# State-space layers: two drives and then two scans on VectorE, products behind pairs of drives, carried states copied by ScalarE

## The chip, the cores and the metric

One Trainium2 chip, all 8 of its cores, one launch. Every core computes the first stage on its own sequence; two cores share one of four sequences. The time of a run is that of its slowest core, in device microseconds.

## What is computed

The reference is four blocks in a row on x (4 x 512 x 256) with a context (4 x 64 x 192): a stack of four state-space (Mamba) layers, then three transformer blocks with self-attention, cross-attention and a feed-forward part. The change is in the first block alone:

```python
def mamba_block(x, ip_w, cw, cb, xp_w, dtp_w, dtp_b, A_log, Dp, op_w):
    xz = jnp.einsum('bsd,ed->bse', x, ip_w)
    xi, z = jnp.split(xz, 2, axis=-1)
    conv = causal depthwise convolution of xi, 4 taps, + cb
    xi = jax.nn.silu(conv)
    xdbl = jnp.einsum('bse,fe->bsf', xi, xp_w)
    dt, Bm, Cm = jnp.split(xdbl, [DR_, DR_ + DS_], axis=-1)
    dt = jax.nn.softplus(jnp.einsum('bsr,er->bse', dt, dtp_w) + dtp_b)
    A = -jnp.exp(A_log)
    dA = jnp.exp(dt[..., None] * A)
    dBu = dt[..., None] * Bm[:, :, None, :] * xi[..., None]
    # over the sequence: h = dA * h + dBu ; y = sum over the 16 states of h * C
    y = ys + xi * Dp
    y = y * jax.nn.silu(z)
    return jnp.einsum('bse,de->bsd', y, op_w)
# h = concat(silu(ctx @ w1) @ w2, x); four times h = h + mamba_block(rmsnorm(h)); rmsnorm(h)
```

## The kernel before

The sequence (576 tokens with the 64 of the context) is cut in 3 chunks of 192 tokens. A layer and a chunk make a window, n = 0 to 11, and a window has 16 slots, one for each state s of the scan; g = 16 n + s counts them through. 512 channels lie as 4 blocks of 128 partitions, so a tile of a slot has 128 x 768 elements (128 x 772 for the scan, with one column ahead of each block that holds the state carried in).

In a slot the work goes like this:

- SyncE loads b_c, the rows B and C of one state spread over 128 partitions, into one of 10 buffers (`load_state`). It waits until the product ten slots back is done. In SyncE's order the loads stand among the loads of weights and diagonals for the next layer.
- ScalarE makes `decays(n, s)`: four exponentials of 192 columns into PSUM, in one of 2 buffers, so it waits for the scan two slots back. At even s a small copy ahead of them sets the first columns of two drives, from the carried states or from zeros.
- VectorE makes `drive(n, s)` (steps_times_x times B, both from SBUF, into one of 4 buffers) and `scan(n, s)` (tensor_tensor_scan of decays, in PSUM, and drives, into one of 8 buffers of states).
- GpSimd multiplies the states by C (`states_times_c`, 6 buffers). It waits for the scan, and also for drive g + 2, which puts its start behind that drive. Each fourth slot, in chunks 0 and 1, it first copies the last column of four states into `states_between_chunks`.
- TensorE adds the product into Y in PSUM with an identity matrix (`add_up`, 4 matrix instructions), LAG slots behind.

VectorE's order is written out: in slot j first drive j + 1, then scan j; the drive of state 0 of the next window comes after scan 15, so that scans 14 and 15 of a window stand side by side and so do drives 0 and 1. At GATE_SLOT it multiplies Y of the window before by its gate, at DTX_SLOT, after the scan, it makes steps_times_x of the next window, and at NORM_SLOT, after the scan, it normalizes the window after the next.

The projections of the coming windows are laid into the slots by two tables. `ITEMS_AT` gives TensorE's items behind the add of a slot: ms (mean square), xi, cv (convolution), xp, dt, z, out. `READS_AT` gives ScalarE's reading of them, behind the decays of slot j + 2. They share 2 PSUM banks, so an item waits until the item two before it has been read. Reading cv takes a table load, four SiLU, the SiLU of the gates and a table load; reading dt takes a table load, four softplus and a table load. Windows -2 to 0 have tables of their own (`EARLY_ITEMS_AT`, `EARLY_READS_AT`), which the change leaves alone.

Of the kernel before, what the change touches and what calls it, by code (L numbers as in the profile page):

```python
# [38 lines left out]
KI = DI // P  # L39
# [64 lines left out]
class Banks:  # L104
# [31 lines left out]
    def when_taken(self, engine, use):  # L136
# [5 lines left out]

LAG = 2
KEEP = 4
KI2 = KI // 2
ITEMS_AT = {0: [("cv", 1, 0), ("cv", 1, 1)],
            1: [("xp", 1, 0)],
            4: [("dt", 1, 0), ("dt", 1, 1)],
            7: [("z", 1, 0)],
            8: [("z", 1, 1), ("out", -1, 0)],  # L150
            9: [("ms", 2, 0)],
            13: [("xi", 2, 0), ("xi", 2, 1)]}
READS_AT = {2: [("cv", 1, 0), ("cv", 1, 1)],
            3: [("xp", 1, 0)],
            6: [("dt", 1, 0), ("dt", 1, 1)],
            8: [("z", 1, 0)],
            9: [("z", 1, 1)],
            10: [("out", -1, 0), ("ms", 2, 0)],
            15: [("xi", 2, 0), ("xi", 2, 1)]}
FINAL_AT = 11  # L160
# [3 lines left out]
AHEAD = 2  # L164
SQUARE_SLOT = 9
RATES_SLOT = 14
FIRST_WINDOW = -2
# [62 lines left out]
def mamba_stack(nc, a, hT, IDENT, MEAN, ONE, EPSC, prefetch):  # L230
    ctx = ExitStack()
    with ctx:
# [93 lines left out]
        with nc.Block() as block:  # L326
# [227 lines left out]
            def _(act):  # L554
# [85 lines left out]
                def silu_z(n):  # L640
                    cols = KI * TM
                    work.when_taken(act, ("z", n, KI2 - 1))
                    act.activation(ZS[:, n % NZ, 0:cols], ZS[:, n % NZ, 0:cols], ACT.Silu).then_inc(s_zs, 1)

                def decays(n, s):

                    g, length = n * DS + s, TM
                    if s == 0:
# [3 lines left out]
                        act.wait_ge(s_zero, 4)  # L652
                    wait(act, s_scan, g - NDA + 1)
                    c = n % NCH
                    if g < NDA:
# [51 lines left out]
            @block.gpsimd  # L707
            def _(pool):
                pool.memset(XPAD[:, :, 0:PAD], 0.0).then_inc(s_zero, 1)
                pool.memset(ONE[:, :], 1.0).then_inc(s_zero, 1)  # L710
                pool.memset(EPSC[:, :], EPS).then_inc(s_zero, 1)
                pool.memset(HZ[:, :, :], 0.0).then_inc(s_zero, 1)
                pool.memset(ZD[:, :], 0.0).then_inc(s_zero, 1)
                for g in range(NU * DS):
                    n, length = g // DS, TM
                    pool.wait_ge(s_scan, g + 1)
                    pool.wait_ge(s_u, min(g + 3, NU * DS))
                    if n % NCH < NCH - 1 and g % KEEP == KEEP - 1:

                        last = g % NHB + 1  # L720
                        ends = H[:, last - KEEP:last, :].rearrange("p b (c t) -> p b c t", c=KI)[:, :, :, TM]
                        pool.tensor_copy(HP[:, g % DS - KEEP + 1:g % DS + 1, :], ends).then_inc(s_kept, 1)
                    wait(pool, s_y, g - NG + 1)
                    pool.tensor_tensor(blocks(G[:, g % NG, :], n), scanned(H[:, g % NHB, :], n)[:, :, 1:1 + length],  # L724
                                       BC[:, g % NBB, 1, 0:length].unsqueeze(1).broadcast_to([P, KI, length]),
                                       ALU.mult).then_inc(s_hc, 1)

            @block.vector
            def _(dve):
# [48 lines left out]
                def scan(n, s):  # L778
                    g, length = n * DS + s, TM
                    dve.wait_ge(s_u, g + 1)  # L780
                    dve.wait_ge(s_da, g + 1)
                    wait(dve, s_hc, (g - NHB) // KEEP * KEEP + KEEP)
                    w = KI * (1 + length)
# [12 lines left out]
                for n in range(FIRST_WINDOW, NU):  # L796
                    for j in range(DS):

                        if n >= 0:
                            if j + 1 < DS:  # L800
                                drive(n, j + 1)
                            if j == GATE_SLOT and n >= 1:
# [5 lines left out]
                        if j == EARLY_DTX.get(n, DTX_SLOT) and 0 <= n + 1 < NU:  # L808
                            drive_rows(n + 1)
                        if j == DS - 1 and 0 <= n + 1 < NU:  # L810
                            drive(n + 1, 0)
                        if n == NU - 1 and j == FINAL_AT + 2:
# [964 lines left out]
```

## Time and profile before

| what | us |
|---|---|
| median of 3 runs | 1328.05 |
| lowest and highest | 1326.13, 1346.96 |
| the profiled execution | 1324.69 |
| its span on the slowest core (core 7) | 1322.8 |
| spans of the eight cores | 1309.4 to 1322.8 |
| VectorE busy | 851.9 (64%) |
| ScalarE busy | 723.0 (55%) |
| GpSimd busy | 612.5 (46%) |
| TensorE busy | 1161.4 (88%) |

Shares over the whole span mix two stages: the state-space layers up to some 600 us, and the attention blocks behind them. Each is read by itself. A timeline gives start and duration of each instruction, or of several of one kind in a row (x2), and in brackets how long the engine had been idle before it and what ended the wait. On VectorE neighbouring instructions overlap by some 0.08 us, so distances are taken from start to start.

### The profile page before, as it was taken

The page shows a single profiled execution, that of the slowest core. Times are in us where ns is not written, and L with a number is a line of the kernel's source. Part 1 is how long each engine was busy: PE and PEld are TensorE (multiplying, and loading weights), DVE is VectorE, ACT ScalarE, POOL GpSimd, SP SyncE. Part 2 cuts the span into 40 slices and gives each one's busy share as a digit, 9 for nine tenths or more (in the row PEclk, how much of TensorE's full clock was granted, in tenths as well). Part 3 has the DMA queues.
Part 4 walks back from the last instruction along what each step waited for, and adds up shares of the span by engine and source line. Part 5 has one row for each costly group of instructions (what it writes and reads, how often), then busy time and mean ns, then how long its engine had stood idle before and what let it go on. Part 6 is the DMA issues. An engine that isn't in the chain of part 4 may idle for free.

```text
span 1322.8 us, 16450 instructions; the slowest of 8 cores (1309.4 to 1322.8 us)
## 1 busy us (share of the span) xinstructions
PE 1161.4 (88%) x5352; PEld 793.3 (60%) x5352; DVE 851.9 (64%) x1068; ACT 723.0 (55%) x1788; POOL 612.5 (46%) x418
## 2 busy tenths in 40 slices
PE   8779888899888888776899888889999999899887
PEld 7556666666666666444455477445656877345566
DVE  2989999999999999992466371145562622244242
ACT  4677877877877787762465533344452323344221
POOL 0545665665566566662698520056772200066110
PEclk9799999999999999987799899989999999989988
DMA  4254322533242122204100030200001310200000
GB/s 114 81 142 137 112 72 63 130 112 92 71 112 81 64 73 66 73 30 150 56 1 1 1 127 32 96 1 1 1 24 73 116 44 0 96 1 1 1 1 8
DMA packets 45508, 81.29 MB, mean 61 GB/s; under 512 B 12272, under 2 KB 40944, under 8 KB 43248
## 3 DMA queue, kind: packets, MB, share of 16 engines
q1 hardware_dynamic: 45424, 80.23, 19.6%
q8 instruction: 45, 0.74, 0.2%
q14 instruction: 39, 0.32, 0.1%
HBM read 78.35 MB, written 1.90 MB: 61 GB/s over the span
## 4 chain that ended last, share of the span: by engine, by line
PE 44%; DVE 4%; ACT 3%; issue 2%; POOL 1%; DMA 0%; SPq 0%; DVEq 0%; ACTq 0%
PE PS L1224 7%; PE PS L1233 6%; PE PS L1252 6%; PE PS L1307 4%; PE PS L1181 4%; PE PS L1315 3%; PE PS L1162 3%; PE PS L1156 3%; PE PS L1170 2%; PE PS L1202 2%; PE PS L1146 1%; PE PS L1189 1%; PE PS L1141 1%; PE PS L1293 1%; PE PS L1193 1%
## 5 line engine op out<-in xcount | busy, mean ns | idle before, releaser
L724 POOL TENSOR_TENSOR states_times_c<-states,b_c 128x768 f32<-128x768 f32 x192 | 333.2, 1738 | 234.0 <-DVE drives L774 182.7
L1115 POOL TENSOR_SCALAR probs<-probs,inverse_sums 128x512 f32<-128x512 f32 x160 | 247.7, 1562 | 275.3 <-DVE inverse_sums L1587 275.3
L784 DVE TENSOR_TENSOR_SCAN states<-decays,drives 128x772 f32<-128x772 f32 x192 | 335.5, 1752 | 17.1 <-issue 10.2
L531 PE MATMUL Y<-states_times_c,identity 128*128 128x512 f32 (+1 forms) x768 | 275.6, 499 | 34.2 <-POOL states_times_c L724 26.0
L665 ACT ACTIVATE decays<-steps,minus_a 128x192 f32<-128x192 f32 x768 | 277.2, 407 | 38.0 <-DVE states L784 37.6
L531 PEld LDWEIGHTS Y<-states_times_c,identity 128*128 128x128 f32 x768 | 142.6, 192 | 146.2 <-issue 100.0
L774 DVE TENSOR_TENSOR drives<-steps_times_x,b_c 128x768 f32<-128x768 f32 x192 | 204.3, 1068 | 6.8 <-DMA b_c<-bc_rows 6.8
L1427 ACT ACTIVATE probs<-PS,minus_max 128x512 f32<-128x512 f32 x160 | 110.0, 688 | 133.8 <-DVE minus_max L1581 133.8
L1581 DVE TENSOR_REDUCE minus_max<-PS 128x1 f32<-128x512 f32 x160 | 103.0, 686 | 55.4 <-PE PS L1224 55.4
L1233 PEld LDWEIGHTS PS<-identity,probs 128*128 128x128 f32 x640 | 73.9, 149 | 66.7 <-issue 40.4
L1224 PE MATMUL PS<-keys,queries 64*128 64x512 f32 (+1 forms) x320 | 97.9, 684 | 16.6 <-ACT probs L1427 15.7
L1233 PE MATMUL PS<-identity,probs 128*128 128x128 f32 x640 | 95.2, 295 | 1.1 <-POOL probs L1115 0.7
L1252 PE MATMUL PS<-probs_turned,value_rows 128*64 128x256 f32 (+1 forms) x640 | 87.6, 398 | 1.2 <-DVE attended L1601 1.2
L480 PE MATMUL work<-mamba_normed,mamba_weights 128*128 128x192 f32 x384 | 70.8, 334 | 3.2 <-ACT steps L632 2.1
L1121 POOL TENSOR_TENSOR probs<-probs,cross_stats 128x512 f32<-128x512 f32 x20 | 20.8, 1042 | 113.1 <-DVE cross_stats L1621 113.1
L480 PEld LDWEIGHTS work<-mamba_normed,mamba_weights 128*128 128x128 f32 x384 | 65.0, 194 | 8.4 <-issue 4.4
L1593 DVE COPY probs_turned<-PS 128x512 f32<-128x512 f32 x80 | 54.6, 682 | 23.6 <-PE PS L1233 23.6
L491 PE MATMUL work<-conv_in,conv_diagonals 128*128 128x192 f32 x384 | 67.5, 335 | 0.0
L1307 PE MATMUL PS<-normed,ff_weights 128*128 128x256 f32 x256 | 65.1, 397 | 2.5 <-issue 2.5
L491 PEld LDWEIGHTS work<-conv_in,conv_diagonals 128*128 128x128 f32 x384 | 66.6, 198 | 1.0
L1307 PEld LDWEIGHTS PS<-normed,ff_weights 128*128 128x128 f32 x256 | 51.1, 200 | 10.5 <-issue 2.9
L1224 PEld LDWEIGHTS PS<-keys,queries 64*128 64x128 f32 (+1 forms) x320 | 26.2, 193 | 48.6 <-issue 39.0
(152 smaller groups left out, 1449.9 us busy)
## 6 DMA issues: line engine op xcount, KB each, us to landing
b_c<-bc_rows SPq DMA_DIRECT2D x192, 192.0 KB, 3.0
self_weights<-self_w SPq DMA_DIRECT2D x2, 3072.0 KB, 15.6
cross_weights<-cross_w SPq DMA_DIRECT2D x2, 3072.0 KB, 10.7
ff_weights<-ff_w SPq DMA_DIRECT2D x2, 3072.0 KB, 10.7
mamba_weights<-mamba_a SPq DMA_DIRECT2D x3, 1423.0 KB, 7.9
out_weights<-out_w SPq DMA_DIRECT2D x4, 1024.0 KB, 4.9
conv_diagonals<-diagonals SPq DMA_DIRECT2D x3, 1024.0 KB, 7.3
mamba_out_weights<-mamba_b SPq DMA_DIRECT2D x4, 512.0 KB, 8.0
```

The costliest lines, as they stand in the source:

```text
L480: mm = pe.matmul(part(j), w[:, at + k * 2 * DI:at + k * 2 * DI + P], HN[:, k, 0:length], start=(k == 0), stop=(k == KD - 1))
L491: mm = pe.matmul(part(c % 2), DG[:, c, j, :], XPAD[:, c, start + j:start + j + length], start=(j == 0), stop=(j == DC - 1))
L531: mm = pe.matmul(Y[:, x:y], IDENT[:, :], G[:, g % NG, x:y], start=(s == 0), stop=(s == DS - 1), skip_group_check=True)
L665: ins = act.activation(scanned(DAR[:, g % NDA, :], n)[:, k, 1:1 + length], DT[:, n % 2, k * length:(k + 1) * length], ACT.Exp, scale=NEGA[ ...
L724: pool.tensor_tensor(blocks(G[:, g % NG, :], n), scanned(H[:, g % NHB, :], n)[:, :, 1:1 + length], BC[:, g % NBB, 1, 0:length].unsqueeze(1 ...
L774: dve.tensor_tensor(scanned(U[:, g % NUB, :], n)[:, :, 1:1 + length], blocks(DTX[:, n % 2, :], n), BC[:, g % NBB, 0, 0:length].unsqueeze(1 ...
L784: dve.tensor_tensor_scan(H[:, g % NHB, 0:w], DAR[:, g % NDA, 0:w], U[:, g % NUB, 0:w], 0.0, ALU.mult, ALU.add).then_inc(s_scan, 1)
L1115: pool.tensor_scalar(PR[:, e % NPR, :], PR[:, e % NPR, :], INV[:, e % NPR:e % NPR + 1], None, ALU.mult).then_inc(s_pn, 1)
L1224: pe.matmul(PS[:, B_S + (2 * q + j) % 3, :], Q[r:r + RG[l], (b * NTL[l] + t) % NQR, i * P:(i + 1) * P], keys, start=True, stop=True).then_ ...
L1233: mm = pe.transpose(PS[:, B_T + e % 2, kt * P:(kt + 1) * P], PR[:, e % NPR, kt * P:(kt + 1) * P], IDENT[:, :])
L1252: mm = pe.matmul(PS[r:r + RG[l], B_V, tt % 2 * QB:(tt % 2 + 1) * QB], VT[:, kt, c:c + RG[l]], PT[:, it % 2, kt, j, :], start=(kt == 0 and ...
L1307: mm = pe.matmul(PS[:, B_S + g % 3, h * QB:(h + 1) * QB], w1[:, k, at:at + P], normed(b)[:, k, :], start=(k == 0), stop=(k == KD - 1))
```

## The change

VectorE makes drives in pairs: at an even slot j the drives of slots j + 2 and j + 3 (across the window's end too), then scan j, and in slot j + 1 scan j + 1 alone. The first two drives of all are made ahead of window 0. GpSimd's product g waits for both drives of the pair after the next one. The carried states are copied by ScalarE, ahead of the decays two slots on. The scan waits for exactly the product eight back. LAG is 3, and some items and readings move by a slot.

```diff
-LAG = 2
+LAG = 3
+GROUP = 2
 ITEMS_AT = {0: [("cv", 1, 0), ("cv", 1, 1)],
-            1: [("xp", 1, 0)],
-            4: [("dt", 1, 0), ("dt", 1, 1)],
-            7: [("z", 1, 0)],
-            8: [("z", 1, 1), ("out", -1, 0)],
+            2: [("xp", 1, 0)],
+            5: [("dt", 1, 0), ("dt", 1, 1)],
+            7: [("z", 1, 0), ("out", -1, 0)],
+            8: [("z", 1, 1)],
             9: [("ms", 2, 0)],
-            13: [("xi", 2, 0), ("xi", 2, 1)]}
+            13: [("xi", 2, 0)],
+            14: [("xi", 2, 1)]}
 READS_AT = {2: [("cv", 1, 0), ("cv", 1, 1)],
-            3: [("xp", 1, 0)],
+            5: [("xp", 1, 0)],
             6: [("dt", 1, 0), ("dt", 1, 1)],
             8: [("z", 1, 0)],
-            9: [("z", 1, 1)],
-            10: [("out", -1, 0), ("ms", 2, 0)],
-            15: [("xi", 2, 0), ("xi", 2, 1)]}
+            9: [("out", -1, 0)],
+            10: [("z", 1, 1), ("ms", 2, 0)],
+            14: [("xi", 2, 0)],
+            15: [("xi", 2, 1)]}
-SQUARE_SLOT = 9
-RATES_SLOT = 14
+SQUARE_SLOT = 10
+RATES_SLOT = 11
...
+                def keep(g):
+                    if g // DS % NCH < NCH - 1 and g % KEEP == KEEP - 1:
+                        act.wait_ge(s_scan, g + 1)
+                        last = g % NHB + 1
+                        ends = H[:, last - KEEP:last, :].rearrange("p b (c t) -> p b c t", c=KI)[:, :, :, TM]
+                        act.activation(HP[:, g % DS - KEEP + 1:g % DS + 1, :], ends, ACT.Copy).then_inc(s_kept, 1)
...
                     wait(act, s_scan, g - NDA + 1)
+                    if g >= NDA:
+                        keep(g - NDA)
...
                     pool.wait_ge(s_scan, g + 1)
-                    pool.wait_ge(s_u, min(g + 3, NU * DS))
-                    if n % NCH < NCH - 1 and g % KEEP == KEEP - 1:
-                        last = g % NHB + 1
-                        ends = ...
-                        pool.tensor_copy(HP[:, g % DS - KEEP + 1:g % DS + 1, :], ends).then_inc(s_kept, 1)
+                    pool.wait_ge(s_u, min(g // GROUP * GROUP + 3 * GROUP, NU * DS))
...
-                    wait(dve, s_hc, (g - NHB) // KEEP * KEEP + KEEP)
+                    wait(dve, s_hc, g - NHB + 1)
...
+                        if n >= 0 and j % GROUP == 0:
+                            for ahead in range(j + GROUP, j + 2 * GROUP):
+                                if ahead < DS:
+                                    drive(n, ahead)
+                                elif n + 1 < NU:
+                                    drive(n + 1, ahead - DS)
                         if n >= 0:
-                            if j + 1 < DS:
-                                drive(n, j + 1)
                             if j == GATE_SLOT and n >= 1:
                                 gate(n - 1)
                             scan(n, j)
...
-                        if j == DS - 1 and 0 <= n + 1 < NU:
-                            drive(n + 1, 0)
+                        if n == -1 and j == DS - 1:
+                            for first in range(GROUP):
+                                drive(0, first)
```

## Rows read from the trace of the kernel before

**Rows 1.** The page: its first line.

```profile
span 1322.8 us, 16450 instructions; the slowest of 8 cores (1309.4 to 1322.8 us)
```

**Rows 2.** Busy time by stretch: stretch, its length, busy us of each engine.

```profile
135.00:554.00 419.00, 368.40 (x1582) 267.33 (x1582) 409.69 (x322) 323.93 (x845) 255.22 (x169) 0.99 0.31 87
```

**Rows 3.** Timeline of VectorE, end of window 3 and window 4: start, duration.

```profile
222.88 3.41 DVE L784 TENSOR_TENSOR_SCAN states<-decays,drives 128x772 f32<-128x772 f32 x2
226.21 1.79 DVE L774 TENSOR_TENSOR drives<-steps_times_x,b_c 128x768 f32<-128x768 f32 x2
227.93 1.75 DVE L784 TENSOR_TENSOR_SCAN states<-decays,drives 128x772 f32<-128x772 f32 x1
...
232.12 2.41 DVE L774 TENSOR_TENSOR drives<-steps_times_x,b_c 128x768 f32<-128x768 f32 x1
234.46 1.75 DVE L784 TENSOR_TENSOR_SCAN states<-decays,drives 128x772 f32<-128x772 f32 x1
...
238.75 1.03 DVE L774 TENSOR_TENSOR drives<-steps_times_x,b_c 128x768 f32<-128x768 f32 x1
239.70 0.94 DVE L792 TENSOR_TENSOR mamba_gates<-Y,mamba_gates 128x768 f32<-128x768 f32 x1
...
244.06 1.76 DVE L784 TENSOR_TENSOR_SCAN states<-decays,drives 128x772 f32<-128x772 f32 x1 [0.89 <-DVE drives L774]
...
246.59 1.76 DVE L784 TENSOR_TENSOR_SCAN states<-decays,drives 128x772 f32<-128x772 f32 x1
...
255.51 1.75 DVE L784 TENSOR_TENSOR_SCAN states<-decays,drives 128x772 f32<-128x772 f32 x1
...
267.88 0.76 DVE L746 SCALAR_TENSOR_TENSOR mamba_normed<-stream,mamba_weights,mamba_rstd 128x192 f32<-128x192 f32 x2
...
274.48 1.75 DVE L784 TENSOR_TENSOR_SCAN states<-decays,drives 128x772 f32<-128x772 f32 x1
```

**Rows 4.** Timeline of GpSimd, window 4 and the last products.

```profile
229.64 4.08 POOL L724 TENSOR_TENSOR states_times_c<-states,b_c 128x768 f32<-128x768 f32 x2
234.67 1.67 POOL L724 TENSOR_TENSOR states_times_c<-states,b_c 128x768 f32<-128x768 f32 x1 [0.95 <-DVE drives L774]
...
593.64 4.95 POOL L724 TENSOR_TENSOR states_times_c<-states,b_c 128x768 f32<-128x768 f32 x3 [1.68 <-PE Y L531]
```

**Rows 5.** Timeline of ScalarE in window 4: cv, dt and xi.

```profile
236.24 0.22 ACT L663 ACTIVATE drives<-states_between_chunks 128x8 f32<-128x8 f32 x1 [2.55 <-DVE states L784]
...
237.81 1.28 ACT L613 ACT_TABLE_LOAD   x1
...
242.51 1.46 ACT L665 ACTIVATE decays<-steps,minus_a 128x192 f32<-128x192 f32 x4
...
248.38 0.22 ACT L663 ACTIVATE drives<-states_between_chunks 128x8 f32<-128x8 f32 x1 [1.07 <-DVE states L784]
...
253.92 1.46 ACT L665 ACTIVATE decays<-steps,minus_a 128x192 f32<-128x192 f32 x4
...
271.66 0.49 ACT L606 ACTIVATE conv_in<-work 128x384 f32<-128x384 f32 x1 [0.81 <-PE work L480]
```

**Rows 6.** Timeline of SyncE's DMA queue in window 1.

```profile
87.10 0.32 SPq L392 DMA_DIRECT2D b_c<-bc_rows  x1
...
107.27 4.95 SPq L392 DMA_DIRECT2D b_c<-bc_rows  x6
```

**Rows 7.** Timeline of VectorE in windows 0, 1 and 11.

```profile
67.98 1.76 DVE L784 TENSOR_TENSOR_SCAN states<-decays,drives 128x772 f32<-128x772 f32 x1 [2.70 <-issue]
...
87.61 1.76 DVE L784 TENSOR_TENSOR_SCAN states<-decays,drives 128x772 f32<-128x772 f32 x1 [3.86 <-issue]
...
114.93 0.96 DVE L774 TENSOR_TENSOR drives<-steps_times_x,b_c 128x768 f32<-128x768 f32 x1 [1.88 <-DMA b_c<-bc_rows]
...
118.44 1.75 DVE L784 TENSOR_TENSOR_SCAN states<-decays,drives 128x772 f32<-128x772 f32 x1
...
554.30 1.76 DVE L784 TENSOR_TENSOR_SCAN states<-decays,drives 128x772 f32<-128x772 f32 x1 [0.60 <-DVE drives L774]
```

## What the change will do to the time

> **What bounds the kernel now.** The page comes first: 1322.8 us of span on the slowest core [rows 1]; 192 scans of 1.75 us, 16 in each of twelve windows, are the largest thing on VectorE. The busy time by stretches says where the change can matter. From 135 to 554 us, nine of the twelve windows, VectorE is busy 409.69 of 419 us [rows 2]; the attention layers behind 607 us are not touched. Then I read VectorE's timeline of one window [rows 3], GpSimd's and ScalarE's of the same stretch [rows 4, 5], and the places where VectorE waited for something else [rows 6, 7]. I call the scans of a window S0 to S15 and count from S0 of window 4, at 227.93.
>
> The window lasts 46.55 us (227.93 to 274.48), and windows 4 to 10 take the same, (554.30 - 227.93) / 7 = 46.6 [rows 3, 7]. In it the reader is to see three things. First, a slot (a drive and a scan) takes 2.63 us although drive and scan alone take 0.86 and 1.67: the product on GpSimd starts 0.21 us after the scan (234.67 against 234.46) and lasts 1.67, so it ends 0.2 us after the next drive has begun, and the drive takes 1.03 [rows 3, 4]. Second, at the window's start GpSimd has a backlog, two products run without a gap (4.08 us for two), and the drive at 232.12 takes 2.41 us: it waits for a whole product, 2.34 us to the next scan where 0.86 would do [rows 3, 4]. Third, VectorE is idle in one place, 0.89 us before S5 at 244.06, and there ScalarE sets the time: four decays, a table load, four SiLU, the gate's SiLU, a table load, four decays [rows 5]. From S2 (234.46) to S5 (244.06) is 9.60 us, whatever VectorE does between.
>
> **The regular pair after the change.** Two scans in a row took 3.33 us (222.88 to 226.21), two drives in a row 1.72 (226.21 to 227.93): 5.05 us a pair, the same as two slots without contention [rows 3]. The gain is only in contention. Both products of a pair start behind its drives: 0.21 + 3.32 = 3.53 us after the first scan (three products without a gap took 4.95 and run 1.65 apart), and the next drives come at 3.33. So one drive of a pair is held for 0.1 us, not two: 5.15 us a pair against 5.26. The window's end becomes a pair like any other, and the 1.5 us of the 2.41 us drive goes. GpSimd's copies (0.20 us, four in a window, 32 in all) go with it; where one stood ahead of a product the drive behind was 0.17 us longer, some 0.7 us a window. A sum by VectorE alone is thus 8 x 5.15 = 41.2, plus 0.77 for the gate (0.94 at 239.70, less 0.07 of overlap with its neighbour and the 0.1 that it covers), 0.95 for steps_times_x and 0.62 for the norm (0.68 less 0.06): 43.5 us, 3.0 less than now.
>
> **What eats it.** The decays have two buffers still, and their order on ScalarE is by slot as before. cv is still read at slot 2, between decays 4 and decays 5. Decays 4 waits for S2, which now starts at 5.15, not 6.53. S5 can't come before S2 + 9.60, plus 0.1 for the carried copy that ScalarE now makes ahead of decays 5 (priced by its neighbour, the small copy at 236.24, whose 0.22 us delays the next instruction by 0.12; between nothing and 0.22). VectorE's own work from S2 to S5 shrinks from 8.7 to 5.15 + 0.87 + 1.67 = 7.7 us, because S5 is now the second of its pair. So S5 stands at 14.85, and the idle time before it grows from 0.89 to 2.0.
>
> The same once more at dt, read at slot 6 between decays 8 and 9. Decays 8 begins, with its small copy, 1.79 us after S6 (246.59 to 248.38), and decays 9 ends at 255.38, 8.79 us after S6 [rows 3, 5]. Now S9 was ready just then (255.51) and nothing was lost. After: S6 at 14.85 + 1.66 + 1.72 = 18.2; VectorE alone would have S9 at 18.2 + 5.15 + 1.67 + 0.95 = 26.0; ScalarE allows it at 18.2 + 8.79 + 0.15 = 27.15. Another 1.1 us.
>
> The rest: S9 to S10 3.38, S10 to S12 5.15, S12 to S14 5.77 with the norm (3.33 + 0.68 + 1.74), S14 to S0 5.15, together 19.45 against 18.97 now. The window is 27.15 + 19.45 = 46.6 us, against 46.55. **Nothing is left.** What the pairs save before S2 and at the drives, ScalarE's two table-bound stretches take back.
>
> What is moved without a price: out and z1 change places, xp and out are read a slot or two later, xi 1 is multiplied and read a slot after xi 0. Each has a margin by the same count: rstd is there some 3.5 us before the norm; dt's product is some 2 us ahead of its reading. The tightest is xi. Now the second conv_in copy starts 3.78 us after the norm (267.88 to 271.66) and decays 0 ends 5.7 us after it; one group of adding matmuls comes between, 1.45 us, so 7.2 us; S0 is due 7.6 us after the norm. 0.4 us to spare. The exact waits of the scan for g - 7 products cost nothing: the product eight back runs two slots after its scan. LAG = 3 leaves TensorE's last add 1.7 us before the gate wants it.
>
> **The edges.** Window 0: two more drives stand ahead of the first scan, 1.72 us, but the work is only moved. Its end is set by ScalarE's cv stretch (2.70 us idle before S11 at 67.98 [rows 7]), which starts from S8. S8 comes 1.2 us later by the two drives, S11 then again by ScalarE, and from dt on the chain is the old one. I take 0.
>
> Window 1 is where a transfer decides. SyncE issues b_c for state 9 at 87.10, when product 15 is done, then weights and diagonals, and b_c for state 10 only at 107.27 [rows 6]; drive 10 waited 1.88 us for it and began at 114.93, 27.3 us after S0 at 87.61 [rows 7]. The product that opens this comes 5.1 us behind the norm in both kernels. But the new drive 10 is wanted ahead of S8, at 21.5, together with drive 11, and two ready scans are queued behind them. They go at 27.3 and 28.2, S8 at 29.05, S10 at 29.05 + 1.67 + 0.95 + 3.38 = 35.05, where it was 30.8 (118.44) [rows 7]. ScalarE catches up meanwhile. Loss 4 us.
>
> The last window has no cv or dt. By pairs S12 comes 31.7 us after S0, and from there GpSimd runs six products without a pause, 1.65 us each [rows 4]: the last ends 0.2 + 6 x 1.65 = 10.1 later, 41.8 us after S0. Now it is 598.59 - 554.30 = 44.3 [rows 4, 7]. Gain 2.5 us.
>
> **The sum**, against the profiled execution's own 1324.7 us: window 0 0, window 1 +4, windows 2 to 10 about 0, last -2.5: 1326.2. That execution lies 3.4 us under the median of the three, 1328.05, so as a median 1329.6, say 1330.
>
> **Which goes first at steps_times_x.** It now stands between S8 and S9, arrives 1.67 us after S8, while the first product runs (until 1.89) and the second is queued behind it. No row shows a VectorE instruction waiting with a second product queued. The drive at 232.12 came 0.1 us after the second of two products had begun and waited for all of it [rows 3, 4]. I take it that steps_times_x, which asks first, gets in: 0.1 us. The other end is that both products go first.
> The Trainium skill (SBUF — State Buffer, Who interferes with whom) says that a VectorE instruction with two SBUF inputs and a GpSimd one that reads SBUF exclude each other for the whole instruction, and that the order of issue decides. By that rule steps_times_x goes in between and the sum stays 1330; with both products first it would be the first rival's time. The 2.41 us drive agrees with the rule's blocking; no row here shows the queued case.
>
> **Rivals.**
> A, both products go first: S9 at S8 + 3.33 + 0.95 = 4.3, where ScalarE allows 3.8: 0.5 us in nine windows, and in windows 0 (its norm after S4) and 1, where ScalarE isn't the bound, 1.6 us each. Sum 7.7: 1337. For it: two products ran without a gap in 4.08. Against it: the order of arrival. It decides only beyond the 0.5 us that ScalarE leaves.
> B, slower: the xi chain. Norm to S0 has 0.4 us to spare. If xi 1 or decays 0 comes later, by one more group of adds, 1.45 us, S0 is 1.0 us late in ten windows: 1340; two groups and it is past 2%. For it: TensorE is in order and now alternates adds and products of xi. Against it: the adds then due are of products long finished.
> C, faster: ScalarE's two stretches don't bind, because part of them (cv's matmuls, the SiLU) is where VectorE idles anyway. Then nine windows of 43.5: -27.5 + 4 - 2.5, as a median 1302. Against it: 9.60 us from S2 to S5, with ScalarE busy from end to end of it.
>
> **Chances.** Forecast 0.45, A 0.25, B 0.15, C 0.15. B past 2% about 0.07, C past 2% about 0.08. Two per cent, 26 us, is about what a measurement of this kernel can tell from no change: within it 0.85, faster 0.08, slower 0.07. The range takes in A and B to 1345 and half way to C, 1312; the copy's price (0 to 0.22, twice in eight windows) moves it by under 2 us.
>
> **What would show it.** Right: drives of 1.03 us once a pair and no 2.4 us drive; S2 to S5 9.6 to 9.8 us with some 2 us idle before S5; about 1 us idle before S9; a wait of some 6 us for b_c ahead of S8 in window 1; windows of 46.4 to 47.1. Wrong: windows near 43.5 (C), steps_times_x of 2.5 us (A), idle time before S0 (B), or waits for b_c in other windows.

## The result, and the profile after

The change made the kernel 0.4% slower: a median of 1330.58 us over 18 runs against 1326.1, ratio 1.0038 with a 95% interval of 1.0027 to 1.0050. The profiled execution took 1329.11 us, its slowest core (now core 0) 1327.2. The forecast was 1330 and a range of 1312 to 1345. In some executions of either kernel the cores of one die show a lower clock and take longer; the ratio and its interval leave these out.

The page shows less work on VectorE and GpSimd, and no less time. The busy times, and the groups of products, scans and drives:

```profile
span 1327.2 us, 16482 instructions; the slowest of 8 cores (1309.4 to 1327.2 us)
...
PE 1162.7 (88%) x5352; PEld 791.7 (60%) x5352; DVE 833.2 (63%) x1068; ACT 725.9 (55%) x1820; POOL 600.7 (45%) x386
...
L732 POOL TENSOR_TENSOR states_times_c<-states,b_c 128x768 f32<-128x768 f32 x192 | 326.2, 1721 | 276.4 <-DVE drives L782 263.5
...
L792 DVE TENSOR_TENSOR_SCAN states<-decays,drives 128x772 f32<-128x772 f32 x192 | 329.6, 1747 | 35.8 <-issue 35.8
...
L782 DVE TENSOR_TENSOR drives<-steps_times_x,b_c 128x768 f32<-128x768 f32 x192 | 178.8, 970 | 13.0 <-DMA b_c<-bc_rows 13.0
```

VectorE is busy 18.7 us less than the 851.9 of before. The idle time ahead of scans is now 35.8 us where it was 17.1: the 18.7 us have become waiting. Ahead of drives it is 13.0 where it was 6.8, put down to b_c. In the nine windows of [rows 2] VectorE is busy 391.77 us where it was 409.69, in the same 419 us:

```profile
135.00:554.00 419.00, 373.08 (x1596) 270.25 (x1597) 391.77 (x324) 324.65 (x870) 244.76 (x144) 0.98 0.33 86
```

VectorE's timeline of window 4 (start, duration, idle time before), the answer to [rows 3]:

```profile
235.31 3.41 DVE L792 TENSOR_TENSOR_SCAN states<-decays,drives 128x772 f32<-128x772 f32 x2
238.64 1.88 DVE L782 TENSOR_TENSOR drives<-steps_times_x,b_c 128x768 f32<-128x768 f32 x2
240.44 3.41 DVE L792 TENSOR_TENSOR_SCAN states<-decays,drives 128x772 f32<-128x772 f32 x2
...
250.16 1.76 DVE L792 TENSOR_TENSOR_SCAN states<-decays,drives 128x772 f32<-128x772 f32 x1 [1.97 <-issue]
...
258.71 1.75 DVE L792 TENSOR_TENSOR_SCAN states<-decays,drives 128x772 f32<-128x772 f32 x1
260.38 1.02 DVE L774 TENSOR_TENSOR steps_times_x<-steps,conv_out 128x768 f32<-128x768 f32 x1
262.55 1.77 DVE L792 TENSOR_TENSOR_SCAN states<-decays,drives 128x772 f32<-128x772 f32 x1 [1.14 <-issue]
...
281.97 1.75 DVE L792 TENSOR_TENSOR_SCAN states<-decays,drives 128x772 f32<-128x772 f32 x1
```

S0 to S15 are again the scans of a window. A pair takes 5.13 us (235.31 to 240.44), and the 2.4 us drive is gone. But VectorE waits 1.97 us before S5 and 1.14 before S9. The window lasts 46.66 us, against 46.55. ScalarE in the same stretch, the answer to [rows 5], says for what:

```profile
243.80 1.28 ACT L616 ACT_TABLE_LOAD   x1
245.09 1.35 ACT L618 ACTIVATE conv_out<-work,mamba_weights 128x192 f32<-128x192 f32 x4
246.32 0.86 ACT L646 ACTIVATE mamba_gates<-mamba_gates 128x768 f32<-128x768 f32 x1
247.20 1.28 ACT L624 ACT_TABLE_LOAD   x1
248.49 0.23 ACT L654 ACTIVATE states_between_chunks<-states 128x16 f32<-128x16 f32 x1
248.63 1.44 ACT L678 ACTIVATE decays<-steps,minus_a 128x192 f32<-128x192 f32 x4
...
256.92 1.28 ACT L633 ACT_TABLE_LOAD   x1
258.22 1.35 ACT L635 ACTIVATE steps<-work,mamba_weights 128x192 f32<-128x192 f32 x4
259.59 1.28 ACT L639 ACT_TABLE_LOAD   x1
260.88 0.23 ACT L654 ACTIVATE states_between_chunks<-states 128x16 f32<-128x16 f32 x1
261.02 1.44 ACT L678 ACTIVATE decays<-steps,minus_a 128x192 f32<-128x192 f32 x4
```

From 243.80 on ScalarE has no gap up to decays 5, which end at 250.07, and S5 starts at 250.16; the same at 262.46 and 262.55 for S9. The carried copy takes 0.23 us and delays what follows by 0.14.

Where the 4.4 us between the two profiled slowest cores lie, window by window (from S0 to S0, us; before core 7, after core 0):

| stretch | before | after | difference |
|---|---|---|---|
| up to S0 of window 0 | 35.4 | 36.2 | +0.8 |
| window 0 | 52.2 | 51.9 | -0.3 |
| window 1 | 47.1 | 54.1 | +7.0 |
| windows 2 to 10 | 419.5 | 419.2 | -0.3 |
| window 11 up to the gate | 45.9 | 43.9 | -2.0 |
| from there to the end | 722.6 | 721.8 | -0.8 |

The first row says little: S0 of window 0 comes at 29.0 to 35.4 us on the eight cores before and at 30.1 to 36.3 after. So the loss is window 1, less the gain in the last window. VectorE there, and SyncE's issues, the answers to [rows 7] and [rows 6]:

```profile
88.16 3.42 DVE L792 TENSOR_TENSOR_SCAN states<-decays,drives 128x772 f32<-128x772 f32 x2 [3.86 <-issue]
...
106.34 3.42 DVE L792 TENSOR_TENSOR_SCAN states<-decays,drives 128x772 f32<-128x772 f32 x2
118.14 1.83 DVE L782 TENSOR_TENSOR drives<-steps_times_x,b_c 128x768 f32<-128x768 f32 x2 [8.39 <-DMA b_c<-bc_rows]
```

```profile
89.09 2.11 SPq L362 DMA_DIRECT2D diagonals<-zero_rows  x1
107.06 0.63 SPq L370 DMA_DIRECT2D diagonals<-mamba_a  x1
...
109.78 5.67 SPq L395 DMA_DIRECT2D b_c<-bc_rows  x6
```

VectorE sits 8.39 us with scans 8 and 9 behind the drive in its order. The drive waits for b_c of state 10, the first of the six loads at 109.78. SyncE works in order too. It issues the zeroing of the diagonals until 91.20 and then stands still until 107.06, because the code lets it spread the diagonals only when the zeroes have landed, and the load comes behind the spreading. Window 1 took 52.1 to 54.1 us on cores 0, 3, 4 and 6, and 46.9 to 47.6 on the other four; before it was 45.2 to 48.8.

### The profile page after: what moved, and what is told of

Its sections match the earlier page's. It is cut to its first block, busy times and chain, and to the rows that moved or that the text cites. A ratio compares the mean times of both kernels' runs of the same rounds, so it can differ in the third digit from the quotient of the medians.

```text
span 1327.2 us, 16482 instructions; the slowest of 8 cores (1309.4 to 1327.2 us)
## 1 busy us (share of the span) xinstructions
PE 1162.7 (88%) x5352; PEld 791.7 (60%) x5352; DVE 833.2 (63%) x1068; ACT 725.9 (55%) x1820; POOL 600.7 (45%) x386
## 4 chain that ended last, share of the span: by engine, by line
PE 44%; DVE 4%; ACT 3%; issue 2%; POOL 1%; DMA 0%; SPq 0%; DVEq 0%; ACTq 0%
PE PS L1237 7%; PE PS L1246 6%; PE PS L1265 6%; PE PS L1320 4%; PE PS L1194 4%; PE PS L1328 3%; PE PS L1175 3%; PE PS L1169 3%; PE PS L1183 2%; PE PS L1215 2%; PE PS L1159 1%; PE PS L1202 1%; PE PS L1154 1%; PE PS L1306 1%; PE PS L1206 1%
## 5 line engine op out<-in xcount | busy, mean ns | idle before, releaser
L732 POOL TENSOR_TENSOR states_times_c<-states,b_c 128x768 f32<-128x768 f32 x192 | 326.2, 1721 | 276.4 <-DVE drives L782 263.5
L792 DVE TENSOR_TENSOR_SCAN states<-decays,drives 128x772 f32<-128x772 f32 x192 | 329.6, 1747 | 35.8 <-issue 35.8
L534 PE MATMUL Y<-states_times_c,identity 128*128 128x512 f32 (+1 forms) x768 | 281.9, 506 | 19.2 <-POOL states_times_c L732 14.1
L782 DVE TENSOR_TENSOR drives<-steps_times_x,b_c 128x768 f32<-128x768 f32 x192 | 178.8, 970 | 13.0 <-DMA b_c<-bc_rows 13.0
L1237 PE MATMUL PS<-keys,queries 64*128 64x512 f32 (+1 forms) x320 | 98.2, 686 | 16.6 <-ACT probs L1440 15.7
L483 PE MATMUL work<-mamba_normed,mamba_weights 128*128 128x192 f32 x384 | 73.9, 339 | 20.7 <-DVE mamba_normed L754 8.0
L494 PE MATMUL work<-conv_in,conv_diagonals 128*128 128x192 f32 x384 | 64.4, 326 | 0.0
L494 PEld LDWEIGHTS work<-conv_in,conv_diagonals 128*128 128x128 f32 x384 | 63.1, 190 | 0.6
L1320 PEld LDWEIGHTS PS<-normed,ff_weights 128*128 128x128 f32 x256 | 51.2, 201 | 10.4 <-issue 2.9
```

The lines of the kernel that those rows point to most:

```text
L483: mm = pe.matmul(part(j), w[:, at + k * 2 * DI:at + k * 2 * DI + P], HN[:, k, 0:length], start=(k == 0), stop=(k == KD - 1))
L494: mm = pe.matmul(part(c % 2), DG[:, c, j, :], XPAD[:, c, start + j:start + j + length], start=(j == 0), stop=(j == DC - 1))
L534: mm = pe.matmul(Y[:, x:y], IDENT[:, :], G[:, g % NG, x:y], start=(s == 0), stop=(s == DS - 1), skip_group_check=True)
L782: dve.tensor_tensor(scanned(U[:, g % NUB, :], n)[:, :, 1:1 + length], blocks(DTX[:, n % 2, :], n), BC[:, g % NBB, 0, 0:length].unsqueeze(1 ...
L792: dve.tensor_tensor_scan(H[:, g % NHB, 0:w], DAR[:, g % NDA, 0:w], U[:, g % NUB, 0:w], 0.0, ALU.mult, ALU.add).then_inc(s_scan, 1)
L1237: pe.matmul(PS[:, B_S + (2 * q + j) % 3, :], Q[r:r + RG[l], (b * NTL[l] + t) % NQR, i * P:(i + 1) * P], keys, start=True, stop=True).then_ ...
```

## The experiments

Ratios are to the kernel before. Runs 5 to 8 have a single time each, with the kernel before at 1325.76 us beside them; run 9 has one too, beside 1324.45 to 1328.19. Window lengths are read on the core named, from its timeline.

**1. cv behind decays 5.** The first stretch of ScalarE moved out from between the two decays of a pair.

```diff
 ITEMS_AT = {0: [("cv", 1, 0), ("cv", 1, 1)],
-            2: [("xp", 1, 0)],
+            3: [("xp", 1, 0)],
-READS_AT = {2: [("cv", 1, 0), ("cv", 1, 1)],
+READS_AT = {3: [("cv", 1, 0), ("cv", 1, 1)],
```

> The changed kernel with cv read at slot 3, behind decays 5, in place of slot 2 (xp one slot later on TensorE); windows 1 to 10. Theory (ScalarE's stretch between two decays of a pair sets the end): the idle time of 1.97 us before S5 goes, S5 comes at about 12.9 us and S6 at about 16.5 (0.3 us of waiting for decays 6, now behind cv), S9 stays 9.0 us behind S6 by the dt stretch, windows of about 44.9 us instead of 46.65, the time down by some 17 us, ratio to the kernel before 0.991. Rival (the stretch only fills time in which VectorE waits for something else, TensorE's cv or the port shared with GpSimd): the idle time moves to S6 or S7 and the windows stay at 46.5 or over, ratio 1.003.

Ratio 0.9998 (0.9974 to 1.0021). In windows 2 to 10 of core 2 S5 came at 12.8 us and S6 at 16.4 to 16.6, as the theory has it: the idle time before S5 is gone. The windows followed only in part: they took 44.7 to 47.2 us, short and long ones mixed. VectorE in window 6, a long one:

```profile
324.37 3.41 DVE L792 TENSOR_TENSOR_SCAN states<-decays,drives 128x772 f32<-128x772 f32 x2
...
349.43 0.96 DVE L774 TENSOR_TENSOR steps_times_x<-steps,conv_out 128x768 f32<-128x768 f32 x1 [1.68 <-ACT steps L635]
...
352.18 1.76 DVE L792 TENSOR_TENSOR_SCAN states<-decays,drives 128x772 f32<-128x772 f32 x1 [1.79 <-ACT decays L678]
...
371.59 1.75 DVE L792 TENSOR_TENSOR_SCAN states<-decays,drives 128x772 f32<-128x772 f32 x1
```

steps_times_x waits for dt, and dt for TensorE. Its timeline, first window 4 (45.0 us), then window 6 (47.2 us):

```profile
244.48 1.56 PE L534 MATMUL Y<-states_times_c,identity 128*128 128x512 f32 x4 [3.44 <-DVE mamba_gates L800]
...
251.60 1.56 PE L507 MATMUL work<-b_c_rows,mamba_weights 16*128 16x192 f32 x8
```

```profile
335.64 2.93 PE L534 MATMUL Y<-states_times_c,identity 128*128 128x512 f32 x4 [3.42 <-DVE mamba_gates L800]
...
345.61 1.56 PE L507 MATMUL work<-b_c_rows,mamba_weights 16*128 16x192 f32 x8
```

Both windows have the same 3.4 us of idle time, in which TensorE waits for the gate. In window 6 the first adds behind it take nearly twice as long, 2.93 us for four, and dt's product comes 21.24 us after S0 (324.37) instead of 18.4 (S0 at 233.21). The busy time of the same 7.5 us of both, with the granted clock in the third column from the end:

```profile
244.20:251.70 7.50, 7.22 (x31) 4.60 (x31) 7.19 (x7) 7.21 (x19) 4.91 (x4) 1.00 0.50 154
335.40:342.90 7.50, 7.26 (x23) 5.03 (x23) 7.19 (x7) 6.79 (x16) 4.91 (x4) 0.59 0.22 55
```

The clock is 2.4 GHz in the one, mostly 1.2 in the other. So the theory held for its own stretch, and the gain then ran into a third engine.

**2. dt behind decays 9**, steps_times_x after S9.

```diff
-            5: [("dt", 1, 0), ("dt", 1, 1)],      # ITEMS_AT
+            6: [("dt", 1, 0), ("dt", 1, 1)],
-            6: [("dt", 1, 0), ("dt", 1, 1)],      # READS_AT
+            7: [("dt", 1, 0), ("dt", 1, 1)],
-DTX_SLOT = 8
+DTX_SLOT = 9
```

> The changed kernel with dt read at slot 7, behind decays 9, and steps_times_x made after S9 (dt's product a slot later). Theory: the 1.13 us of idle time before S9 goes, S8 to S10 takes 3.33 + 0.95 + 1.72 = 6.0 us instead of 7.25, windows of about 45.5 us, 11 us less in all, ratio to the kernel before 0.996. S5 keeps its 1.97 us. Rival: the idle time only moves ahead of S10 (decays 10 behind dt), windows unchanged at 46.65.

Ratio 1.0132 (1.0018 to 1.0245), from three times that lie far apart (1334.64, 1338.19 and 1351.92 us): slower, by how much is open. S8 to S10 shrank to 5.99 us as expected (260.97 to 266.96), but 2.1 and 0.8 us of waiting came up at S12 and S13, and most windows took 46.4 or 48.5 us. Neither theory nor rival had this. The next items, z, out and ms, need the banks that dt's reading frees. In window 4 of core 5 TensorE waited 1.90 us for that reading before it could begin z, and what stands behind it moved too. VectorE in that window:

```profile
266.96 3.41 DVE L792 TENSOR_TENSOR_SCAN states<-decays,drives 128x772 f32<-128x772 f32 x2
274.25 1.76 DVE L792 TENSOR_TENSOR_SCAN states<-decays,drives 128x772 f32<-128x772 f32 x1 [2.07 <-issue]
276.83 1.76 DVE L792 TENSOR_TENSOR_SCAN states<-decays,drives 128x772 f32<-128x772 f32 x1 [0.81 <-ACT decays L678]
```

**3. Both moves.**

> Both moves: cv read at slot 3, dt read at slot 7, steps_times_x after S9. Theory: windows 2 to 10 are then bound by VectorE's own sum, 43.5 to 43.9 us; about 28 us less than the changed kernel, ratio to the kernel before 0.982. Rival (another chain is right behind: xi, or TensorE): windows of 45 us or more.

Ratio 0.9968 (0.9951 to 0.9985). Windows 2 to 9 took 44.6 to 46.8 us on core 3: mostly the rival, another chain is right behind. Window 10, which has no norm, took 43.2 to 43.3 us on seven of the eight cores (44.4 on one). That is within 0.4 us of VectorE's own sum in the prediction, 43.5 less 0.62 for the norm, so that sum was about right.

**4. The transfers of window 1.**

```diff
                 for n in range(NU):
                     for s in range(NBB, DS):
                         load_state(n, s)
...
+                    if n == 0:
+                        load_weights(1)
+                        load_out_weights(1)
+                        zero_diagonals()
                     if n + 1 < NU:
                         store_rows(n + 1)
                         for s in range(NBB):
                             load_state(n + 1, s)
-                    if n == 0:
-                        load_weights(1)
-                        load_out_weights(1)
-                        zero_diagonals()
```

> The changed kernel with SyncE's weights of layer 1, its output weights and the zeroing of the diagonals issued ahead of window 1's rows and b_c loads, in place of behind them. Theory (window 1 of 54.1 us on four cores is the wait for b_c of states 10 and 11, queued behind these transfers): VectorE waits under 1 us for b_c in window 1, that window is 47 us on every core, the slowest core loses 6 to 7 us, ratio to the kernel before 0.999. Rival (it is the spreading of the diagonals, 4-byte writes, that delays b_c, and it stays in its place): window 1 keeps 3 us or more of the wait; or window 0 grows because its own rows now queue behind the weights.

Window 1 took 46.93 to 46.97 us on all eight cores, with no wait for b_c. S8 came 23.3 us after S0 and not 31.7. The ratio is 1.0001 (0.9986 to 1.0016): of the 0.38% nothing that can be measured is left. The spreading of the diagonals kept its place and cost nothing there, so that half of the rival is out. The other half showed on two cores: window 0 stayed at 52.0 us on the slowest core, but took 53.1 and 53.4 on cores 0 and 4, where the kernel with the change had at most 52.8. On core 0 VectorE waited 2.39 us for b_c at its end.

**5. cv at slot 3, xp's product left early, dt's product earlier.**

```diff
             2: [("xp", 1, 0)],                     # ITEMS_AT, as in the change
-            5: [("dt", 1, 0), ("dt", 1, 1)],
+            4: [("dt", 1, 0), ("dt", 1, 1)],
-READS_AT = {2: [("cv", 1, 0), ("cv", 1, 1)],
-            5: [("xp", 1, 0)],
+READS_AT = {3: [("cv", 1, 0), ("cv", 1, 1)],
+            4: [("xp", 1, 0)],
```

> The changed kernel with cv read at slot 3, but xp's product left at slot 2, xp read at slot 4 and dt's product at slot 4. Theory (in the run with cv at slot 3 the gain of 2 us before S5 was given back before S9, because TensorE, in order, had dt's product behind one more group of adds, and later still at half clock): with dt's product ahead of that, ScalarE never waits for it, the idle time before steps_times_x goes, S9 stands 9.0 us behind S6, all of windows 2 to 9 take 44.7 to 45.0 us, some 15 us less than the changed kernel. Rival (the half clock alone decides, whatever the order): windows scatter between 44.7 and 47.2 as before.

Missed. One time of 1326.26 us, beside 1325.76 of the kernel before; windows 2 to 9 of 45.7 to 47.4 us on core 5. TensorE takes its work in order. With xp's product at slot 2 it stood 4.4 us before it, waiting for cv's reading, and came out at the lower clock. Its timeline in window 5:

```profile
292.94 2.77 PE L501 MATMUL work<-conv_out,mamba_weights 128*48 128x192 f32 x8 [4.39 <-ACT conv_out L618]
```

The same eight take 1.5 us in run 1. It is neither the order of dt alone (theory) nor the clock alone (rival): the order makes the gap, and the clock lengthens what stands behind it.

**6. The kernel before with cv at slot 3** (xp a slot later too).

```diff
-            1: [("xp", 1, 0)],                     # ITEMS_AT of before
+            2: [("xp", 1, 0)],
-READS_AT = {2: [("cv", 1, 0), ("cv", 1, 1)],
-            3: [("xp", 1, 0)],
+READS_AT = {3: [("cv", 1, 0), ("cv", 1, 1)],
+            4: [("xp", 1, 0)],
```

> The kernel before with cv read at slot 3 (xp's product and reading a slot later too). Theory (without pairs each decay has the same lead, so it is all one after which of them cv stands): the idle time of 0.9 to 1.2 us moves from S5 to S6, windows stay at 46.5 within 0.4 us, the time is unchanged. Rival (slot 2 was simply a bad place, pairs or no pairs): windows of 45.6 us or less, 10 us less in all.

1326.23 us, windows 2 to 10 of 46.5 to 47.1 us on core 1, the idle time of 0.90 us now before S6. In window 4 of that core:

```profile
244.12 1.76 DVE L784 TENSOR_TENSOR_SCAN states<-decays,drives 128x772 f32<-128x772 f32 x1 [0.90 <-DVE drives L774]
```

So slot 2 was not bad in itself. It became bad with the pairs.

**7. Pairs with the old slots.** `ITEMS_AT`, `READS_AT`, SQUARE_SLOT and RATES_SLOT as in the kernel before, the rest as changed.

> Pairs, LAG 3 and ScalarE's copies as in the changed kernel, but the items and readings in the slots of the kernel before. Theory: TensorE then waits for cv's reading (xp at slot 1) ahead of the last two adds of the window before, so the gate comes at 13 us instead of 10.3 and S5 at about 15.5; out, the squares and ms are read in one stretch at slot 10, so decays 13 ends at 38.5 where S13 would start at 37.5; windows of about 48 us, 15 us more than the changed kernel. Rival (the new slots hardly matter): 46.6 us.

1390.35 us, windows 1 to 10 of 49.7 to 51.8 us. The place is the expected one, the size is not: the gate waits 5.6 us where 2.7 was worked out, and a window is 4.7 us longer than with the change, where 1.4 was.

```profile
309.00 0.96 DVE L798 TENSOR_TENSOR mamba_gates<-Y,mamba_gates 128x768 f32<-128x768 f32 x1 [5.62 <-PE Y L532]
```

Not all of the 1390 belongs to the layout. Behind the last gate, in the attention layers that the edit doesn't touch, cores 0, 1, 4 and 5 took 742 to 746 us at a granted clock of 0.90 to 0.91. The other four took 719 to 722 at 0.94, as in the kernel with the change. These four end at 1355 to 1366 us. So the pairs in the old slots cost some 3%, and not the 5% of the single time. The new layout gives that back, and no more.

**8. The copies on GpSimd again.** `keep` removed, the copy ahead of the product as before, the scan's wait in groups of four.

> The changed kernel with the carried states copied by GpSimd again, ahead of its product, and the scan's wait for groups of four. Theory: the first drive behind a pair with a copy starts 0.17 us later, in four pairs of a window of chunks 0 and 1, while decays 5 and 9 come 0.1 us earlier; where ScalarE sets the time (S5, S9) only the latter counts. Windows 46.6 us within 0.3. Rival (the copy was worth its 0.7 us a window, as in the kernel before): windows of 47.2 us.

1326.5 us; windows 2 to 9 at 46.6 to 46.9 us on core 6, as the theory has it: where ScalarE sets the time, moving the copy bought nothing. One thing was not expected: window 0 took 50.3 us on this core and 50.3 to 51.2 on all, where it was 51.9 to 52.8. Its norm stands between S4 and S5, while one product runs and another is queued. Here GpSimd's copy, 0.33 us, comes between the two products. The norm with the change (core 0), then in this run (core 6):

```profile
48.10 2.20 DVE L754 SCALAR_TENSOR_TENSOR mamba_normed<-stream,mamba_weights,mamba_rstd 128x192 f32<-128x192 f32 x2
```

```profile
47.36 0.76 DVE L749 SCALAR_TENSOR_TENSOR mamba_normed<-stream,mamba_weights,mamba_rstd 128x192 f32<-128x192 f32 x2
```

**9. Gate ahead of drives 6 and 7**, cv at slot 3 as in run 1.

```diff
+                        if j == GATE_SLOT and n >= 1:
+                            gate(n - 1)
                         if n >= 0 and j % GROUP == 0:
                             for ahead in range(j + GROUP, j + 2 * GROUP):
...
                         if n >= 0:
-                            if j == GATE_SLOT and n >= 1:
-                                gate(n - 1)
                             scan(n, j)
```

> cv read at slot 3 as in the run cv3, and the gate multiplied ahead of drives 6 and 7 in place of behind them. Theory (TensorE's 3.4 us of idle time, waiting for the gate, lets its clock fall to half in some windows, and dt's product is late in just these): the first add of a window starts at 9.6 us instead of 11.3, no stretch of a window behind it shows the half clock, steps_times_x never waits, and windows 2 to 10 are all 44.7 to 45.1 us; 15 us less than the changed kernel. Rival (TensorE is late by its sheer work, clock or no clock): dt's product comes at the same time as before and windows scatter up to 47.2.

1320.28 us. TensorE waits 1.6 us for the gate, not 3.4, and steps_times_x never waits. But windows 2 to 9 are 44.7 to 45.4 us or 46.7 to 47.5: the lower clock now shows later, behind a second gap (run 10). Half a hit.

**10. Together**: run 9, the transfers of run 4, and in window 0 the norm behind S5.

> cv read at slot 3, gate ahead of drives 6 and 7, SyncE's weights of layer 1 ahead of window 1's rows and loads, and in window 0 the norm behind S5 in place of S4. Theory: windows 2 to 10 as in the run before (44.9 us), window 1 45.3 us on every core, window 0 up to 1.4 us shorter; slowest core 22 to 25 us less than with the changed kernel, ratio to the kernel before 0.985. Rival: the gain stops at that of cv3, ratio 0.995 to 1.0.

Ratio 0.9933 (0.9896 to 0.9970), between theory and rival. Window 1 is down to 45.2 to 46.9 us on every core. The norm of window 0 takes 0.76 us, but the window is only 0.7 us shorter than with the change (51.2 or 52.0 us; 53.5 on core 4), where up to 1.4 was expected. The long windows remain, and TensorE shows why. Window 3 of core 0 (47.0 us):

```profile
198.16 1.89 PE L507 MATMUL work<-b_c_rows,mamba_weights 16*128 16x192 f32 x8 [1.61 <-ACT b_c_rows L629]
199.99 5.49 PE L534 MATMUL Y<-states_times_c,identity 128*128 128x512 f32 x8
```

The stretch of these instructions, with the granted clock third from the end:

```profile
199.00:206.00 7.00, 7.00 (x16) 4.15 (x15) 5.77 (x6) 6.94 (x17) 4.64 (x3) 0.51 0.32 88
```

Eight adding instructions take 5.49 us; they take 2.85 at full clock. Ahead of dt TensorE had waited 1.61 us for the reading of xp, which had been ready for 4 us.

**11. The transfers moved in the kernel before.**

> The kernel before with SyncE's weights of layer 1 ahead of window 1's rows and loads. Theory: without pairs the wait for b_c in window 1 was 1.9 to 3.0 us on the slow cores, so window 1 falls from 47.1 to 48.8 us to about 45.2 on every core and nothing else moves: 2 to 3 us on the slowest core, less than half of what the same move gave to the changed kernel. Rival (the transfers hold up window 0 or the cores equally in both kernels): no difference, or as much as there, 6 us.

Window 1 at 45.2 to 45.9 us on all cores, the other windows unchanged, the slowest core of the profile 1320.7 us: the theory. On the four cores that lose most, the transfers cost the unpaired order 1.9 or 2.0 us (3.6 on one core), and the paired order 5.2 to 7.2 (against run 4).

**12. Together, and xp read at slot 4.**

```diff
 READS_AT = {3: [("cv", 1, 0), ("cv", 1, 1)],
-            5: [("xp", 1, 0)],
+            4: [("xp", 1, 0)],
```

> The kernel of the run best, with xp read at slot 4, behind decays 6, in place of slot 5. Theory (in the run best TensorE sat idle for 1.6 us ahead of dt's product, waiting for xp's reading, and in windows of 46.7 to 47.0 us its next adds ran at half clock, which made ms and decays 12 to 14 late): the idle time shrinks to some 0.3 us, dt's product comes at 17 us instead of 18.3, adds 3 and 4 keep the full clock, all of windows 2 to 10 are 44.7 to 45.4 us, 5 to 8 us less than best, ratio to the kernel before 0.988. Rival (the half clock comes from elsewhere, the earlier 1.6 us that TensorE waits for the gate): windows go on alternating between 45.0 and 47.0.

1307.53 us, ratio 0.9852 (0.9827 to 0.9877): the best of all, better than expected. Windows 2 to 9 take 44.7 to 45.3 us on all eight cores, but for one window of 45.8. TensorE in window 4 of core 5, and its granted clock in a stretch of it:

```profile
241.63 1.53 PE L507 MATMUL work<-b_c_rows,mamba_weights 16*128 16x192 f32 x8 [0.23 <-ACT b_c_rows L629]
```

```profile
244.00:251.00 7.00, 6.15 (x33) 5.16 (x32) 5.73 (x6) 6.94 (x17) 4.50 (x3) 1.00 0.64 198
```

One slot for one small reading of 0.31 us closed a gap on TensorE, and with it the long windows. What is left is dt's stretch on ScalarE, as forecast: 1.27 us of idle time before S9.

```profile
250.35 1.77 DVE L792 TENSOR_TENSOR_SCAN states<-decays,drives 128x772 f32<-128x772 f32 x1 [1.27 <-issue]
```

## Why the prediction was right, and where it wasn't

**The time itself**: 1330 forecast, 1330.58 measured, and that close it is partly luck. The sum made the change 1.5 us slower (1326.2 against 1324.7). Between the two profiled executions it is 4.4 us slower, between the medians 4.5. But the sum was set on the median of three, 1328.05, and 18 runs of the kernel before give 1326.1. A base 2 us too high hid most of the 3 us that were missing.

**The regular pair**: 5.15 us forecast, 5.13 measured, one drive of 1.02 us a pair, no drive of 2.4 us. Right.

**ScalarE's two stretches**: S5 at 14.85 us forecast and measured (250.16 - 235.31), S9 at 27.15 and 27.24, S9 to S0 19.45 and 19.42, the window 46.6 and 46.66. The cause is shown, since each stretch was moved by itself: with cv taken out from between decays 4 and 5 the idle time before S5 went (run 1), with dt taken out S9 came at once (run 2), and without pairs the same move changes nothing (run 6). Rival C, windows of 43.5 us, is out. Where cv is moved and all goes well (run 12) they are 44.7 to 45.3; only the window without a norm came to 43.2 or 43.3, with both stretches moved (run 3).

**Window 1**: the place was right and the size wrong. The term was 4 us (4.2 before rounding) and measured 7.0. It took the transfers to be as fast as in the trace of before, where drive 10 began 27.8 us after the b_c load of state 9 was issued. In the slowest core after it was 30.4 us (87.77 to 118.14), and the wait 8.39 instead of some 6. Of these 2.6 us, 1.9 are in SyncE's wait for the zeroes (13.9 us in core 7 before, 15.9 in core 0 after) and 0.7 in the landing of the load of state 10 (7.7 and 8.4 us after its issue). Why they were slower isn't shown. Nor are the transfers the whole of the 7.0: without them window 1 takes 45.2 us in the kernel before (run 11) and 46.9 with the change (run 4). So the transfers are 5.3 us of it, and 1.7 the change costs in this window by itself; there too VectorE waits before S5 and S9, 1.98 and 1.14 us in run 4.

**The last window**: 2.5 us forecast, 2.0 measured. The sum let six products run without a pause. The final norm stands between them as well, and one of its two instructions waited for a product: four products took 6.98 us, then GpSimd waited for scan 14.

```profile
593.24 6.98 POOL L732 TENSOR_TENSOR states_times_c<-states,b_c 128x768 f32<-128x768 f32 x4 [1.82 <-DVE drives L782]
600.42 3.33 POOL L732 TENSOR_TENSOR states_times_c<-states,b_c 128x768 f32<-128x768 f32 x2 [0.20 <-DVE states L792]
```

**Window 0**: taken as nothing; 0.3 us less on the slowest core. The 0 is luck in part. The norm held by a product makes S5 1.4 us late (14.0 us after S0, 12.6 in run 8), which the sum had only under rival A, and run 8's window is 1.6 us shorter. How much of the 1.4 reaches the end of the window depends on what follows: in run 10 the norm isn't held either, and only 0.7 came back. What made up for it in the kernel with the change isn't shown.

**Who goes first at steps_times_x**: as assumed. It took 1.02 us, and the two products then 4.04 us instead of 3.33, so it was the second product that waited:

```profile
253.77 3.33 POOL L732 TENSOR_TENSOR states_times_c<-states,b_c 128x768 f32<-128x768 f32 x2 [4.67 <-DVE drives L782]
258.92 4.04 POOL L732 TENSOR_TENSOR states_times_c<-states,b_c 128x768 f32<-128x768 f32 x2 [1.82 <-PE Y L534]
```

The Trainium skill (SBUF — State Buffer, Who interferes with whom) has it that the order of issue decides; this trace agrees here. The norm of window 0 is two instructions, and only the first came ahead of the second product. The second one asked when that product was in, and waited: 2.20 us for two, against 0.76 in run 8, where the copy stood between the products. So rival A is false for one instruction and true for the second of two.

**Rival B**, the xi chain with 0.4 us to spare: no idle time before S0 in windows 2 to 11. Out for this kernel.

**What the argument had no place for** is TensorE's clock. Its margins were counted at the durations of one window. In the changed kernel that did no harm: there too the granted clock falls, to 0.85 and 0.90 in the stretches 243 to 249 and 249 to 257 us of core 0, but windows 2 to 10 keep to 46.0 to 47.0 us. In runs 1, 5, 9 and 10, which took the slack out of ScalarE's order, windows of 45 and 47 us stood side by side, and in the two long ones shown (runs 1 and 10) TensorE ran at the lower clock.

## What to carry to other kernels

Before grouping work on one engine, look at whether the engines that feed it have to be regrouped too: here a long stretch that lay almost harmlessly between two evenly spaced consumers became a wait once it lay between the two of a pair. In an in-order engine a drive made two slots earlier also asks for its data earlier and holds more ready work behind it when they are late, so look for the one window in which a big transfer stands ahead of small ones. And when a gain vanishes, follow the idle time from engine to engine: here it took cv's slot on ScalarE, then the gate, then a reading of 0.31 us, and the transfers of window 1 besides, before 1.5% could be measured.

## What the runs showed of the hardware

- Of two windows with the same instructions and the same 3.4 us gap on TensorE, one showed the full clock behind it (1.00) and one 0.59 over 7.5 us, with four adding instructions of 1.56 us in the one and 2.93 in the other. Within one profile such windows stood side by side. In run 10 a gap of 1.6 us was followed by the lower clock (0.51 granted over 7 us, 5.49 us for eight adds); with a gap of 0.23 us there (run 12), no long window was left, but one of 45.8 us.
- A VectorE instruction with both inputs in SBUF that arrives while one product runs and another is queued goes in between them (steps_times_x, 1.02 us). The next such instruction doesn't: 1.84 us of the 2.20 us of the norm is its second instruction. With a copy of 0.33 us between the two products that one took 0.41 us (run 8).
- The same transfers don't take the same time on all cores of one run. With the change, SyncE could go on 18.0 us after it had issued the zeroes on core 0 (89.09 to 107.06) and 12.5 us after on core 1; window 1 took 46.9 to 47.6 us on four cores and 52 to 54 on four. The 192 KB load of b_c behind the spread diagonals landed 8.3 us after its issue on core 0, where the median of all 192 such loads is 3.1.
